# Cross and local attention computed in tiles of the matmul array, and integer gating with a deeper ring

**Profiler page.** One profiled execution on the slowest core, in us unless ns is written; L12 is line 12 of the kernel. 1 busy time (PEld: TensorE's weight loads), 2 busy tenths in 40 slices (PEclk: granted clock), 3 DMA queues, 4 the chain that ended last, 5 costly groups with the idle time before them and its releaser, 6 DMA issues. The chain is left out here.

```text
span 2712.4 us, 38703 instructions
## 1 busy us (share of the span) xinstructions
PE 2041.6 (75%) x12264; PEld 1720.3 (63%) x12265; DVE 1434.3 (53%) x4581; ACT 780.8 (29%) x2012; POOL 453.9 (17%) x638
## 2 busy tenths in 40 slices
PE   4178789999999849999999915886850867787445
PEld 3145577777777749999999905885530755666223
DVE  5789755555555421111111153666556529888856
ACT  2111133333333301111111102342346513333155
POOL 3567610000000040000000064332000220000110
PEclk9589899999999869999999957997875885658669
DMA  2100020000000180032232032111000030111100
GB/s 93 32 1 0 1 83 9 8 8 8 8 8 0 38 286 25 23 118 71 71 108 79 25 95 58 30 36 35 0 0 0 0 111 28 34 29 36 45 3 31
DMA packets 133828, 113.57 MB, mean 42 GB/s; under 512 B 60384, under 2 KB 118760, under 8 KB 133736
## 3 DMA queue, kind: packets, MB, share of 16 engines
q1 hardware_dynamic: 120280, 94.67, 11.5%
q10 hardware_dynamic: 10384, 9.45, 1.0%
q0 software_dynamic: 3072, 8.39, 1.0%
HBM read 78.00 MB, written 24.05 MB: 38 GB/s over the span
## 5 line engine op out<-in xcount | busy, mean ns | idle before, releaser
L1483 DVE TENSOR_TENSOR me_h<-me_sg,me_ps_u 128x512 f32<-128x512 f32 x106 | 72.9, 688 | 346.8 <-PE me_ps_u L1414 346.8
L1414 PE MATMUL me_ps_g<-me_xT,me_w 128*128 128x128 f32 x1696 | 208.5, 276 | 12.8 <-DMA me_w<-in_L_ffn_w_s 12.8
L1414 PEld LDWEIGHTS me_ps_g<-me_xT,me_w 128*128 128x128 f32 x1696 | 203.2, 193 | 16.2 <-DMA me_w<-in_L_ffn_w_s 13.2
L1414 PE MATMUL me_ps_u<-me_xT,me_w 128*128 128x128 f32 x1696 | 207.5, 276 | 0.0
L1423 PE MATMUL me_ps_y<-me_w,me_h 128*128 128x256 f32 x848 | 200.6, 379 | 0.0
L1414 PEld LDWEIGHTS me_ps_u<-me_xT,me_w 128*128 128x128 f32 x1696 | 198.8, 193 | 0.0
L991 ACT ACTIVATE ca_e<-ca_main,ca_neg_max 128x256 f32<-128x256 f32 x256 | 119.1, 470 | 211.0 <-DVE ca_neg_max L1039 211.0
L1423 PEld LDWEIGHTS me_ps_y<-me_w,me_h 128*128 128x128 f32 x848 | 153.0, 190 | 16.4
L1463 ACT ACTIVATE me_sg<-me_ps_g 128x512 f32<-128x512 f32 x106 | 63.3, 597 | 337.5 <-PE me_ps_g L1414 337.5
L904 PE MATMUL ca_main<-ca_kT,ca_qT 128*128 128x256 f32 x512 | 135.9, 394 | 4.4 <-DVE carrier L81 3.7
L927 PE MATMUL ca_av<-ca_v,ca_eT 128*128 128x64 f32 x1024 | 131.0, 272 | 8.5 <-DVE ca_eT L1035 8.5
(11 more groups left out here) (414 smaller groups left out, 4610.4 us busy)
## 6 DMA issues: line engine op xcount, KB each, us to landing
me_w<-in_L_ffn_w_e SPq DMA_DIRECT2D x24, 1024.0 KB, 8.6
ss_gb<-scan_g_band SPq DMA_DIRECT2D x15, 512.0 KB, 3.8
me_x_tile<-moe_x_list SPq DMA_DIRECT2D x54, 128.0 KB
moe_y_list<-me_y ACTq DMA_DIRECT2D x53, 128.0 KB
moe_x_list<-mr_zeros SPq DMA_DIRECT2D x1, 5248.0 KB, 23.5
la_vw<-in_ctx SPq DMA_DIRECT2D x24, 128.0 KB, 3.4
x_res<-in_x SPq DMA_DIRECT2D x4, 512.0 KB, 7.9
fa_q<-x_norm SPq DMA_DIRECT2D x8, 256.0 KB, 2.4
```

The source lines that it names most:

```text
L1414: last = nc.tensor.matmul(ps[:, j * P:(j + 1) * P], w13[:, buf, w, kt, f:f + P], xT[:, kt, :], start=(kt == 0), stop=(kt == KD - 1))
L1483: nc.vector.tensor_tensor(h[:, c, :, :].rearrange("p j n -> p (j n)"), sg[:, c, :], ps_u[c][:, :], ALU.mult).then_inc(h_ready[c], 1)
```

**Starting point.**

| | before |
|---|---|
| time, median of 3 runs | 2722.11 us (2722.1 to 2738.88) |
| time of the profiled execution | 2714.17 us |
| its span | 2712.4 us |
| TensorE matmuls busy | 2041.6 us (75%) |
| VectorE busy | 1434.3 us (53%) |
| ScalarE busy | 780.8 us (29%) |
| GpSimd busy | 453.9 us (17%) |
| 400 to 900 us (cross attention): TensorE, VectorE busy in its five stretches of 100 us | 94.97, 89.37, 94.40, 93.35, 90.81; 47.54, 52.54, 61.30, 41.60, 61.44 us |
| 1700 to 1800 us (local attention): TensorE, VectorE, ScalarE, GpSimd busy | 89.33, 68.22, 40.18, 38.51 us |
| 2040 to 2080 us (gating, first phase): VectorE, ScalarE busy | 22.42, 16.35 us |

**Reference program.**

```python
# cross attention: 16 heads of 64, queries from x, keys and values from ctx_1024
q = (x @ Wq).reshape(b, n, h, d)
k = (context @ Wk).reshape(b, m, h, d)
v = (context @ Wv).reshape(b, m, h, d)
sim = jnp.einsum('bihd,bjhd->bhij', q, k) * scale
sim = jnp.where(mask[:, None, None, :], sim, neg)
attn = jax.nn.softmax(sim, axis=-1)
out = jnp.einsum('bhij,bjhd->bihd', attn, v)
return out.reshape(b, n, h * d) @ Wo + bo

# local attention: 16 heads of 16, blocks of 64 queries that see their own and the previous 64 keys
sim = jnp.einsum('bhnwd,bhnjd->bhnwj', qb, kw)
sim = jnp.where(mask[None, None], sim, -jnp.finfo(sim.dtype).max)
attn = jax.nn.softmax(sim, axis=-1)
out = jnp.einsum('bhnwj,bhnjd->bhnwd', attn, vw)

# gating of the 16-bit feed-forward
sig = fixed_qdq_u16(jax.nn.sigmoid(gate))
gate = act_qdq(gate * sig)
o = act_qdq(gate * up)
```

**Change tried.** In cross attention the two heads of a pair use the upper and lower 64 rows of the array for their scores, into two banks, with no zero padding. The weighting is turned round: the values are the stationary operand, 64 columns wide, and each head of the pair writes its own 64 partitions of the transposed output, so no transpose of it is left. The exponentials are divided by their sums before they are transposed. Mask and maximum are one instruction. Projections of the next batch and output products of the previous one are placed between the pairs, and no loop register is used. In local attention a step covers two units; scores use four groups of 32 rows, outputs and sums four groups of 32 columns, and the sums come from a separate product with ones. The output product of a batch is a step behind. In the gating the integer tiles have four buffers, and the rounding of the sigmoid is one tile ahead.

```diff
+        scored = st.sb("scored", [P, 2, 2, 2, S])
...
+
+            def between(b, slot):
+                if b + 1 < B:
+                    if slot == 0:
+                        fill(b + 1, "x", 0)
+                        fill(b + 1, "c", 0)
+                    elif slot in (1, 3, 5, 6):
+                        fill(b + 1, "q", slot // 2)
+                    elif 7 <= slot <= 10:
+                        fill(b + 1, "k", slot - 7)
+                    elif 11 <= slot <= 14:
+                        fill(b + 1, "v", slot - 11)
...
+            for g in range(ALL_PAIRS + 1):
+                b, s = divmod(g, PAIRS)
+                if g < ALL_PAIRS:
+                    scores(g)
+                    between(b, 2 * s)
+                if g >= 1:
+                    turn(g - 1)
+                if g < ALL_PAIRS:
+                    between(b, 2 * s + 1)
+                if g >= 1:
+                    weigh(g - 1)
+            fill(B - 1, "o", 0)
+            fill(B - 1, "o", 1)
+            fill(B - 1, "n", 0)
...
+            def scores(g):
+                b, p = divmod(g, PAIRS)
+                wm.when_read(q_bank[b, p // 2])
+                wm.when_read(k_bank[b, p // 2])
+                (ps0, filled0, _), (ps1, filled1, _) = wm.fill(), wm.fill()
+                for it in range(2):
+                    for ps, filled, lo in ((ps0, filled0, 0), (ps1, filled1, DH)):
+                        last = nc.tensor.matmul(ps[:, it * S:(it + 1) * S],
+                                                qT[lo:lo + DH, b % 2, p, it * P:(it + 1) * P],
+                                                kT[lo:lo + DH, b % 2, p, :], start=True, stop=True)
+                        if it == 1:
+                            last.then_inc(filled, 1)
+
+            def turn(g):
+                pe.wait_ge(norm_done, g + 1)
+                for e_ in range(2):
+                    ps, filled, eT_bank[g, e_] = wt.fill()
+                    for jt in range(2):
+                        for it in range(2):
+                            last = nc.tensor.transpose(ps[:, jt * S + it * P:jt * S + (it + 1) * P],
+                                                       e[:, g % 2, e_, it, jt * P:(jt + 1) * P], core.ident[:, :])
                     last.then_inc(filled, 1)
-                    if dst is xT:
-                        x_use = turned_use
-                for w, w_sem, src, use in ((wq, w_in[0], xT, x_use), (wk, w_in[1], cT, turned_use)):
...
+                for jt in range(2):
+                    for e_ in range(2):
+                        h = 2 * p + e_
+                        last = nc.tensor.matmul(ps_av[g % 2][e_ * DH:(e_ + 1) * DH, 0:S],
+                                                v[:, b % 2, jt, h * DH:(h + 1) * DH], eT[:, g % 2, e_, jt, :],
+                                                start=(jt == 0), stop=(jt == 1))
+                last.then_inc(av_done, 1)
...
+                for it in range(2):
+                    n = 2 * e_ + it
+                    nc.scalar.activation(e[:, g % 2, e_, it, :], scored[:, g % 2, e_, it, :], ACT.Exp, scale=-1.0,
+                                         bias=neg_max[:, g % 2, n:n + 1], accum_out=sums[:, g % 2, n:n + 1]
+                                         ).then_inc(exp_done, 1)
...
+            def turn(g):
+                wt.skip(1)
+                ps, empty = wt.drain()
+                if g >= 2:
+                    act.wait_ge(av_done, g - 1)
+                nc.scalar.activation(eT[:, g % 2, 1, :, :].rearrange("p j s -> p (j s)"), ps[:, :], ACT.Copy
+                                     ).then_inc(empty, 1)
+                if g + 1 < ALL_PAIRS:
+                    exponent(g + 1, 1)
...
+            def scores(g):
+                b = g // PAIRS
+                if g >= 2:
+                    dve.wait_ge(exp_done, 4 * (g - 1))
+                for e_ in range(2):
+                    ps, empty = wm.drain()
+                    for it in range(2):
+                        n = 2 * e_ + it
+                        last = nc.vector.tensor_tensor_reduce(
+                            scored[:, g % 2, e_, it, :], ps[:, it * S:(it + 1) * S], mask_add[:, b, :], -1.0, -NEG,
+                            ALU.add, ALU.min, neg_max[:, g % 2, n:n + 1])
+                    last.then_inc(empty, 1)
+
+            def normalise(g):
+                par = g % 2
+                dve.wait_ge(exp_done, 4 * (g + 1))
+                nc.vector.reciprocal(rsums[:, par, :], sums[:, par, :]).then_inc(recip, 1)
+                dve.wait_ge(recip, g + 1)
+                for e_ in range(2):
+                    for it in range(2):
+                        n = 2 * e_ + it
+                        last = nc.vector.tensor_scalar(e[:, par, e_, it, :], e[:, par, e_, it, :],
+                                                       rsums[:, par, n:n + 1], None, ALU.mult)
+                last.then_inc(norm_done, 1)
+
+            def turn(g):
+                ps, empty = wt.drain()
+                wt.skip(1)
+                if g >= 2:
+                    dve.wait_ge(av_done, g - 1)
+                nc.vector.tensor_copy(eT[:, g % 2, 0, :, :].rearrange("p j s -> p (j s)"), ps[:, :]
+                                      ).then_inc(empty, 1)
...
         bias = st.sb("bias", [P, D])
         ident16 = st.sb("ident16", [P, P], BF16)
         masks = st.sb("masks", [P, 2, 4, P], BF16)
-        own = st.sb("own", [P, 8])
+        own = st.sb("own", [P, 2])
+        ones = st.sb("ones", [P, 2, 2, DH])
         xs = st.sb("xs", [P, 2, 4, D])
         xT = st.sb("xT", [P, 2, KD, S])
-        qd = st.sb("qd", [P, 2, KD, PK, 2 * W])
...
+            def score(n):
+                b, u = divmod(n, NU)
+                pe.wait_ge(q_ready, n + 1)
+                if u == 0:
+                    wm.when_read(kept[b])
+                banks = [ws.fill() for _ in range(RT)]
+                for r in range(RT):
+                    score_bank[n, r] = banks[r][2]
+                for ps, _, _ in banks:
+                    nc.tensor.matmul(ps[:, :], ident16[:, :], masks[:, int(u > 0), :, :], start=True, stop=False)
+                for j in range(4):
+                    nb, kt = divmod(j, KD)
+                    lo = W * (NU * u + nb)
+                    for r, (ps, filled, _) in enumerate(banks):
+                        rows = slice(R * r, R * (r + 1))
+                        last = nc.tensor.matmul(ps[:, j * P:(j + 1) * P], qd[rows, n % 2, kt, nb, :],
+                                                kT[rows, b % 2, kt, lo:lo + P], start=False, stop=(j == 3))
+                        if j == 3:
+                            last.then_inc(filled, 1)
...
+            def weigh(n):
+                b, u = divmod(n, NU)
+                pe.wait_ge(vz_ready, b + 1)
+                for r in range(RT):
+                    wt.when_read(turned_bank[n, r])
                 ps, filled, _ = wa.fill()
-                for k in range(2):
-                    wt.when_read(uses[k])
-                    for j in range(4):
-                        g = 4 * k + j
-                        last = nc.tensor.matmul(ps[:, g * VC:(g + 1) * VC], eT[:, nb % 2, k, j * P:(j + 1) * P],
-                                                vw[:, par, nb, g, :], start=True, stop=True)
+                for j in range(4):
+                    nb, kt = divmod(j, KD)
+                    for what in range(2):
+                        o = (4 * what + j) * W
+                        for h in range(2):
+                            for r in range(RT):
+                                lhs = (ones[:, h, :, :] if what else
...
+            def exponent(n, r):
+                act.wait_ge(max_done, RT * n + r + 1)
+                for j in range(4):
+                    last = nc.scalar.activation(e[:, n % 2, r, j, :], scores.ps[r][:, j * P:(j + 1) * P], ACT.Exp,
+                                                bias=mx[:, n % 2, r, j:j + 1])
+                    if j == 3:
+                        last.then_inc(scores.empty[r], 1)
...
+            def weigh(n):
+                b, u = divmod(n, NU)
                 ps, empty = wa.drain()
-                sums = ps[:, 0:PAIRS * VC].rearrange("p (g c) -> p g c", c=VC)
-                nc.vector.reciprocal(rsum[:, nb % 2, :], sums[:, :, 2 * DH]).then_inc(recip, 1)
+                half = NU * KD * W
+                nc.vector.reciprocal(rsum[:, :], ps[:, half:2 * half]).then_inc(recip, 1)
                 dve.wait_ge(recip, n + 1)
-                to = W * (nb % 2)
-                for h in range(2):
...
                     if kt == 0:
-                        last.then_inc(spread_half, 1)
-                        pool.wait_ge(spread_half, n + 1)
+                        last.then_inc(q_half, 1)
+                pool.wait_ge(q_half, n + 1)
                 last.then_inc(q_ready, 1)
 
-            def final(b, par):
-                wm.skip(2)
-
...
+                    pool.wait_ge(av.filled[0], NU * (b - 1))
```

(198 more changed lines are left out.)

497 lines of the change are left out of this document (186 added, 311 removed).

**Estimate beforehand.** Cross attention was taken as bound by TensorE, busy 463 of 500 us. Savings of 138 (cross attention), 22 (local attention) and 30 (gating) sum to 190 us, from 2722 to 2532 us, range 2450 to 2610 us.

**Effect.** Run time went down by 7.1%.

The kernel with the change took 2530.51 us, median of 4 runs (2529.01 to 2548.62), against 2730.2 us before in the same runs; the ratio is 0.9288, interval 0.9252 to 0.9324. That is 200 us less. The span of the profiled execution fell from 2712.4 to 2527.3 us.

The account below looks back on a forecast made before the run.

Parts of the forecast that it names:

- The rival, that tiles don't overlap: Whole kernel: array tiles don't overlap in float32, cross attention gives some 60 us, time 2812 us; slower by over 1%: 0.03.
- Scores and weighting of cross attention: Cross attention: paired on array halves, each takes about 57 us in place of 135.9 and 131.0, 153 us less.
- 45 us put against it for shape changes and waits: Cross attention: cost of three tile shape changes in each of 64 pairs and waits on the longer normalisation chain.
- the filled gaps: Cross attention: of TensorE's 37 us of idle, about 15 should go.
- cross attention was forecast at 138: Cross attention: the whole stage was to give about 138 us.
- Local attention, forecast 22 us: Local attention: 22 us less for the stage, counting ScalarE's exponentials in four pieces each.
- The scores: Local attention: four at a time, from 70.5 to 20 to 35 us, some 40 less.
- the weighting: Local attention: 2048 records, four times as many, taking 60 to 90 us against 60.0 before.
- The 256 small exponentials of ScalarE: Local attention: ScalarE's exponentials in four pieces each, counted within the stage's 22 us less; no separate size given.
- Gating, forecast 30 us: Gating: VectorE waits 30.5 us for the sigmoid in the first phase and 4.0 in the second; about 30 go.
- The 4.0 us of the second phase: Gating: VectorE's second-phase wait for the sigmoid, counted beside the first phase's 30.5 us; about 30 us go.

**Why the prediction was right, and where its steps were not.**

The time was forecast as 2532 us and came out at 2530.51; the terms behind it were less good, and their errors cancel. That it came out within 2 us is luck: in the traces cross attention gave 22 us less than forecast, gating 6 less, local attention 32 more, and the scan 11 that weren't forecast. The forecast also started from 2722 us, and the comparison had 2730.2: the saving was 200 us, and 190 had been forecast.

The main cause stands as forecast: products on separate parts of the matmul array run at the same time, two in cross attention and four in local attention, in float32 too. With the scores of both heads taken from one half of the array (the second head's are then those of the first) the kernel took 2585.12 us, 55 us more, though no count, shape or order of an instruction changed, and a pair's scores took 1.92 us in place of 1.06. With the local products kept on their tiles but ordered tile by tile it took 2648.52 us, 118 us more, and 32 records of scores took 2.74 us in place of 1.11. The rival, that tiles don't overlap (2812 us), is out.

Point by point:

- **Scores and weighting of cross attention, forecast 153 us less.** This step failed in size: they gave 92 us, worked out from one pair, or 98 summed over both traces. The forecast took the groups' busy times before, 135.9 and 131.0 us, as what the work cost. But the end of each record overlaps the next group, and a group that comes in many small pieces counts that end each time. From start to start two heads took 3.52 us, 225 us in 64 pairs, not 267; after, they took 2.08 us, 133 us, of which 23 are the longer steps at a change of tile shape. Busy times may be compared between groups of the same grain, not added up.
- **45 us put against it for shape changes and waits.** The shape changes cost 23 us. TensorE's idle time didn't grow, it fell from 51.2 to 38.3 us (592.00 us less 540.80 busy, and 476.00 less 437.74), near the 15 us forecast for the filled gaps. The term was too large and hid a part of the first error: cross attention was forecast at 138 and gave 116 us in the trace, 115 by the medians when put in alone, and 121 between two traces in which it ran at nearly the same lower clock, 0.96 and 0.97.
- **Local attention, forecast 22 us, gave 54.** The scores fell from 70.5 to 20.6 us, more than forecast. The step that failed is the weighting: forecast at 60.0 us before and 60 to 90 after, it fell from 55 to 31 us from start to start, since four of its small records together took 0.06 us, where one of the old took 0.11. The 256 small exponentials of ScalarE, 70.8 us, were feared as a limit; ScalarE was busy 109 of the stage's 193 us, and TensorE waited 34 us for it in all (11.4, 11.3, 8.0 and 3.6 us by its waits). With the other two stages left as before, local attention gave only 36 us by the medians; in that trace TensorE stood 10.8 us in seven stops with nothing but issue ahead of them, and the stage ran at a clock of 0.86 in place of 0.92.
- **Gating, forecast 30 us, gave 24 in the trace, and put in alone 17 by the medians, 14 to 29 by the interval.** The 4.0 us of the second phase didn't go: they are one wait ahead of the first tile, while ScalarE loads its table (1.28 us) and makes the first two conversions, and a deeper ring can't shorten it. From then on VectorE never waited, before or after: ScalarE took 1.65 us a tile after, VectorE's two operations 1.85.
- **Not forecast: the experts and the scan.** The experts' 22 us belong to no part of the change: their stretch took 617 to 618 us in every other trace, also with only old code ahead of it, and 596.0 in the one trace of before. The scan's 10 us less came in every trace with all three parts and in none with one part. It comes with the granted clock: 0.61 in the scan before, 0.64 after, with VectorE busy 314.72 and 314.10 us and TensorE 248.38 and 236.55. The time is lost between 150 and 211 us behind the scan's first step, where the clock was 0.52 before and 0.78 after. Why it rose sooner there stays open.

Sum of the trace: 116 + 54 + 24 + 11 - 22 = 183 of the 185 us between the two spans. The medians differ by 200 us, since the trace of before was 16 us shorter than its median.

**What to carry to other kernels.**

Where a product uses only 64 or 32 rows or columns of the array, put its neighbours on the other parts instead of padding with zeros: even four times as many records, 2048 in place of 512, came out shorter, 31 us in place of 55. Deal the products to the tiles in turn: two products a tile in a row cost nothing, runs of eight and more records for one tile cost 118 us. To price matmuls from a trace, take starts from the timeline; the sum of small groups' busy times was 42 us too high here.

**What the runs showed of the hardware that was not expected.**

- A product that waits for its tile doesn't hold back the next one for another tile, at least for two products of two records each: in the reordered cross attention the records of the two halves still started 14 ns apart, at 2533.41 us. The Trainium skill, page "TensorE: Matmul & The Clock Gate", section "Part 3: Packing small matmuls", says that matmuls start and end strictly in the order of the program. The run doesn't agree: with both products of the first head ahead in the stream and on one half, strict order would have let the second head begin only with the first head's second product, and the group would have lasted longer than its 1.07 us. The record that signals the first head's scores started in the last pair.
- TensorE can stop with nothing but issue ahead of it, in dense small products. With local attention alone changed it stopped seven times for 1.3 to 2.0 us inside or behind such runs, each 0.3 to 1.2 us after a 16 KB block of instructions was fetched; 17 other fetches of the stage, and all 24 of it in the whole change, passed without such a stop.
- The experts show stops with no fetch beside most of them. In the kernel with the new gating alone their first tile ran at one matmul record per 1.4 to 2.1 us:

```profile
1018.41 0.58 PE L1423 MATMUL me_ps_y<-me_w,me_h 128*128 128x256 f32 x1 [0.81 <-issue]
1020.51 0.59 PE L1423 MATMUL me_ps_y<-me_w,me_h 128*128 128x256 f32 x1 [1.51 <-issue]
1021.95 0.58 PE L1423 MATMUL me_ps_y<-me_w,me_h 128*128 128x256 f32 x1 [0.85 <-issue]
```

  The same code in the trace of before ran eight of these in 1.89 us. The DMA engines were busy a third of the time then (34% from 1018 to 1021 us), after full load up to 1009 us, and only one block of instructions was fetched in the 20 us of stops. What starves the engine there was not settled.
